# Shared and routed products of a vision tower's expert layer as single f32 products, with output sums in buffers of their own

## The chip, the cores and the metric

The kernel runs on one core of a Trainium2 chip, as one launch. The metric is the time of that launch on the device in microseconds (us). In the text TensorE, VectorE, ScalarE, GpSimd and SyncE are the core's engines; the rows call them PE (and PEld for the loading of its weights), DVE, ACT, POOL and SP (SPq for the DMA queue that SyncE issues to).

## The reference

A batch of 64 images of 3 x 224 x 224 pixels goes through one layer of a vision tower. Each 16 x 16 patch is projected to 192 numbers; with a class token that makes 197 tokens an image, 12,608 in all. A state-space mixer along the tokens is added. The part that the change touches is the expert layer behind it:

```python
def _L0_ffn_ref(x, router_w, w_gate, w_up, w_down, ws_gate, ws_up, ws_down, sg_w, sg_b):
    probs = jax.nn.softmax(x @ router_w, axis=-1)
    gates, idx = jax.lax.top_k(probs, TOPK_ROUTED)
    gates = gates / jnp.sum(gates, axis=-1, keepdims=True)
    ...
    g = jax.nn.silu(jnp.einsum('bsd,edh->bseh', x, w_gate))
    u = jnp.einsum('bsd,edh->bseh', x, w_up)
    expert_out = jnp.einsum('bseh,ehd->bsed', g * u, w_down)
    routed = jnp.einsum('bse,bsed->bsd', dense_g, expert_out)
    shared = jax.nn.silu(x @ ws_gate) * (x @ ws_up) @ ws_down
    alpha = jax.nn.sigmoid(x @ sg_w + sg_b)
    return alpha * shared + (1.0 - alpha) * routed
...
h = h + _L0_ffn_ref(_layernorm(h, axis=-1), ...)
```

The features are 192, an expert has 192 hidden columns, the shared part 768; each token goes to 2 of 8 experts. Everything is in f32.

## The kernel before

The stages follow one another in the span: embedding and mixer (0 to 280 us), the shared stage (to 732), the routed units (to 1097) and the end stage (to 1217). Each engine has its own program, written out by hand; semaphores join them.

**The shared stage.** The tokens form 25 blocks of 512 (four tiles of 128). A schedule of 25 steps, `PACE = [5, 5, 4] * 8 + [8]`, gives the number of shared chunks in each step; in step p the routing of block p is worked out too and its rows are sent. A chunk is one block times 128 of the 768 hidden columns, so a block has six. 120 chunks (20 blocks) run in these steps; the other 30, of the last five blocks, run in the end stage.

TensorE computes in f32 accuracy with f16 operands. A value x is split into a high f16 part and a low one (x minus the high part). The 192 features of a token take three rows of `xt`: the high part of the first 128, a row with high and low parts of the last 64, and the low part of the first 128. `up(c)` (L1213) makes five f16 products of 512 columns for the gate into `psg` and five for the up part into `psu`. ScalarE's `silu(c)` reads psg, VectorE's `hidden(c)` (L1562) multiplies with psu to f32 `hf`, ScalarE's `high(c)` (L1310) casts it to f16 `hh`, VectorE's `low(c)` (L1571) subtracts to `hl`. `down(c)` (L1225) makes three f16 products of 192 columns for each of four tiles into `pso`, two chunks behind `up`. psg, psu, hf, hh and hl have two buffers each.

Of the next block, GpSimd computes the normalisation (`rstd`), ScalarE writes the normalised rows `xn` and their high part, GpSimd the low part (`x_low`, L1368); then TensorE transposes the rows (L1178, twelve f16 products with the identity), ScalarE copies the result to xt, and TensorE makes the router's 20 f16 products (L1190). GpSimd sends each tile's rows to the two experts chosen, by two indirect DMAs (L1387), eight to a block; it stands in `send(p, 0)`, `send(p, 1)`, `rstd(p+2)`, `send(p, 2)`, `x_low(p+2)`, `send(p, 3)`.

The weights come from one array `w_all` through two stages in SBUF, are scaled and split into `ffn_w_hi` and `ffn_w_lo` by ScalarE and VectorE: four pieces of shared weights ahead of the first chunk, eight of experts during the steps.

**The routed units.** 52 units of 512 rows of one expert. A unit has 15 up products (f16, 512 columns; u_gate, u_up, u_short), silu, `unit_h` and h1 on VectorE, casts and subtractions into `h0h`, `h0l`, `h1s`, 20 down products (L1756), then `y_out` scales the result on ScalarE (L1781) and VectorE (L1859) into one of six `unit_yu` buffers, and GpSimd sends the rows to `parts` by four indirect DMAs (L1816).

**The end stage** (`finish`, L1890). SyncE loads for each of 25 blocks the two routed contributions of its tokens into a ring of five buffers, GpSimd adds the pair, VectorE's `combine` (L2057) adds it to the sums in place, SyncE stores the buffer. On SyncE, `load(b)` stands behind `store(b - 3)` and waits until `store(b - 5)` has landed. Beside this run the 30 late chunks, with the same code as in the shared stage. `combine` of the first blocks stands on VectorE behind the hidden values of the seventh late chunk (`FIRST_COMBINED = 6`).

Of the kernel before, what the change touches and what calls it, by code (L numbers as in the profile page):

```python
# [14 lines left out]
F32 = mybir.dt.float32  # L15
F16 = mybir.dt.float16
# [52 lines left out]
W_SHARED = 4 * HS + NSH * D  # L69
W_EXPERT = 4 * HE + 2 * D  # L70
W_COLS = W_SHARED + E * W_EXPERT
# [812 lines left out]
def weight_pieces():  # L884

    cuts = [n * W_SHARED // 4 for n in range(4)] + [W_SHARED + e * W_EXPERT for e in range(E + 1)]
    return [(lo, hi - lo) for lo, hi in zip(cuts, cuts[1:])]


def load_weights(queue, io, weights, n):  # L890

    at, width = weight_pieces()[n]
    queue.dma_start(weights["stage"][n % 2][:, 0:width], io["w_all"][:, at:at + width]).then_inc(weights["in"][n % 2], 16)
# [18 lines left out]
def feed_forward(nc, io, embedded, mixing, sums, row_out, weights, resid, cls, routed, parts, out, consts):  # L912

    with ExitStack() as ctx:
        t = {"w": [ctx.enter_context(nc.sbuf_tensor(f"ffn_w_{n}", [128, W_COLS], F16)) for n in ("hi", "lo")],
             "ident": consts["ident"],
             "units": ctx.enter_context(nc.sbuf_tensor("units", [128, 2, NU], U32)),
             "expert": ctx.enter_context(nc.sbuf_tensor("expert", [128, NU], F32)),
             "pairs": ctx.enter_context(nc.sbuf_tensor("pairs", [128, 1], U32)),
             "xt": [ctx.enter_context(nc.sbuf_tensor(f"xt{i}", [128, 3, BT], F16)) for i in range(XR)],  # L920
# [3 lines left out]
                ("g_ps", "u_ps", "sg_ready", "hf_ready", "hh_ready", "hl_ready", "down",  # L924
# [55 lines left out]
def shared_weights(t):  # L980

    w = t["w"]
    wa = [x[:, 0:2 * HS].rearrange("p (k h) -> p k h", k=2) for x in w]
    wb = [x[:, 2 * HS:4 * HS].rearrange("p (k h) -> p k h", k=2) for x in w]
    wd = [x[:, 4 * HS:W_SHARED].rearrange("p (m d) -> p m d", m=NSH) for x in w]
    return wa, wb, wd
# [28 lines left out]
def shared_expert(nc, io, outer, sems, t, mixing, row_out, weights, resid, cls, routed, out, consts):  # L1015


    with ExitStack() as ctx:
# [6 lines left out]
        w, ident = t["w"], t["ident"]  # L1025
        wa, wb, wd = shared_weights(t)
        xt, alpha = t["xt"], t["alpha"]
        wr = [sb(f"wr_{n}", [128, 2, E + 1], F16) for n in ("hi", "lo")]
        wrf, tri, ids, ctab = (consts[n] for n in ("w_r", "tri", "ids", "ctab"))
# [12 lines left out]
        pieces = weight_pieces()  # L1042
# [3 lines left out]
        FIRST_STAGED, STAGES_FROM = 4, 6  # L1046

        def staged_at(p):

            n = p - STAGES_FROM + FIRST_STAGED  # L1050
            return n if FIRST_STAGED <= n < len(pieces) else None
# [45 lines left out]
        hf = [sb(f"hf{i}", [128, BT]) for i in range(2)]  # L1097
        hh = [sb(f"hh{i}", [128, BT], F16) for i in range(2)]
        hl = [sb(f"hl{i}", [128, BT], F16) for i in range(2)]
# [5 lines left out]
        px16 = [psx[:, i].bitcast(F16) for i in range(2)]  # L1105

        names = ("class_in", "oh_ready", "rank_ps", "slots_ready", "last_block",
                 "carried", "table", "fill_ready", "fillers", "near", "stage_hi", "stage_lo", "wrf_hi", "wr_ready", "memsets",
# [3 lines left out]
        s.update((name, sems[name]) for name in ("g_ps", "u_ps", "sg_ready", "hf_ready", "hh_ready", "hl_ready", "down",  # L1112
# [17 lines left out]
        def sync(sp):  # L1130
# [7 lines left out]
            def stage_in(n):  # L1138
                if n >= 2:
                    sp.wait_ge(s["stage_lo"], n - 1)  # L1140
                load_weights(sp, io, weights, n)
# [7 lines left out]
            stage_in(2)  # L1149
            stage_in(3)  # L1150
            for b in range(NBLK - 2):
# [4 lines left out]
                if staged_at(b + 1):  # L1156
                    stage_in(staged_at(b + 1))
# [19 lines left out]
        def tensor(pe):  # L1177
            def transposes(b, nt):  # L1178

                pe.wait_ge(s["xlo_ready"], b + 1)  # L1180
                for c in range(3):
                    if c == 2 and b:
                        pe.wait_ge(s["ranks_read"], b)
                    for t in range(nt):
                        o = px16[c // 2][:, (c % 2) * BT + t * 128:(c % 2) * BT + (t + 1) * 128]
                        last = nc.tensor.transpose(o, xs[b % NR][:, t, c * 128:(c + 1) * 128], ident[:])
# [1037 lines left out]
```

## Time and profile before

| | us |
|---|---|
| median of three runs | 1221.39 |
| lowest and highest | 1218.24, 1221.78 |
| the profiled execution | 1218.68 |
| its span | 1216.6 |

| engine | busy us | share of the span |
|---|---|---|
| TensorE products | 1034.0 | 85% |
| VectorE | 868.6 | 71% |
| GpSimd | 636.5 | 52% |
| ScalarE | 557.1 | 46% |

The profile is of one execution. An engine's share is a mean over stages that differ, so each stage is read by itself. In a timeline a row is one instruction or some of one kind in a row; the length runs from the first start to the last end, and since products are pipelined, the time that one costs is read from start to start. What stands in brackets at a row's end is the idle time of the engine before it and what ended it; "issue" is time in which it waited for nothing that the profile shows, "remote" a wait whose releaser the records don't name.

### The profile page before, as it was taken

How to read it: one execution, taken by the hardware profiler on the slowest of the kernel's cores; microseconds unless marked ns; L12 is line 12 of the kernel's file. 1: busy time of each engine (PE TensorE's matmuls, PEld its weight loads, DVE VectorE, ACT ScalarE, POOL GpSimd, SP SyncE). 2: the span in 40 equal slices, each digit the busy share in tenths (PEclk: the TensorE clock that was granted, in tenths of full speed). 3: DMA queues.
4: the chain of work that ended last, by engine and by line, in shares of the span. 5: the costliest groups of instructions: out<-in, count | busy, mean ns of one | idle time of the engine just before them, and what ended most of it. 6: DMA issues, size and time to landing. Idle time of an engine off the chain costs nothing. (4 is left out here: it accounts for less than half of the span.)

```text
span 1216.6 us, 24220 instructions
## 1 busy us (share of the span) xinstructions
PE 1034.0 (85%) x7867; PEld 715.1 (59%) x7868; DVE 868.6 (71%) x2631; ACT 557.1 (46%) x1047; POOL 636.5 (52%) x637
## 2 busy tenths in 40 slices
PE   5989996895999989999999977778777777769884
PEld 5988885893666656566666644444444444436543
DVE  6999675776887888887888665466665666555776
ACT  1245433575555555655555423344444444343321
POOL 0235122004777767777777622456665566654453
PEclk9999998997999999999999999899999999989997
DMA  8778877682232232322223263445555454513996
GB/s 307 269 261 278 282 240 194 159 201 75 70 98 95 80 111 89 117 70 68 70 74 104 99 205 79 99 116 110 125 112 118 107 123 117 125 46 134 314 323 211
DMA packets 192771, 178.63 MB, mean 147 GB/s; under 512 B 127050, under 2 KB 156942, under 8 KB 192650
## 3 DMA queue, kind: packets, MB, share of 16 engines
q1 hardware_dynamic: 158402, 127.47, 38.2%
q0 software_dynamic: 19488, 39.17, 9.2%
q10 hardware_dynamic: 14760, 10.46, 2.7%
q8 instruction: 67, 1.10, 0.4%
q14 instruction: 54, 0.44, 0.1%
HBM read 90.78 MB, written 66.93 MB: 130 GB/s over the span
## 5 line engine op out<-in xcount | busy, mean ns | idle before, releaser
L1816 POOL DMA_INDIRECT parts<-unit_yu,unit_token x208 | 215.5, 1036 | 160.8 <-DVE unit_yu L1859 108.7
L1387 POOL DMA_INDIRECT routed<-rows_w,slot x198 | 214.3, 1082 | 64.2 <-issue 63.7
L514 PE MATMUL ps<-w,sums 128*98 128x192 f32 x768 | 146.0, 334 | 2.0 <-DVE sums L653 2.0
L1568 DVE SCALAR_TENSOR_TENSOR hf<-psu,sg 128x512 f32<-128x512 f32 x120 | 82.9, 690 | 78.5 <-PE psu L1221 34.0
L1308 ACT ACTIVATE sg<-psg 128x512 f32<-128x512 f32 x120 | 71.8, 598 | 141.0 <-PE psg L1221 90.9
L1236 PE MATMUL pso<-ffn_w_hi,hh 128*128 128x192 f16 x480 | 118.8, 247 | 17.3 <-DVE hl L1573 12.4
L514 PEld LDWEIGHTS ps<-w,sums 128*98 128x98 f32 x768 | 120.4, 168 | 9.8 <-DVE sums L653 2.3
L1221 PE MATMUL psg<-xt,ffn_w_hi 128*128 128x512 f16 x360 | 119.0, 385 | 1.0 <-issue 0.8
L1236 PE MATMUL pso<-ffn_w_hi,hl 128*128 128x192 f16 x480 | 118.6, 247 | 0.0
L1236 PE MATMUL pso<-ffn_w_lo,hh 128*128 128x192 f16 x480 | 118.5, 247 | 0.0
L445 POOL TENSOR_TENSOR e_rs<-e_ve,mhalf 98x8 f32<-98x8 f32 x16 | 50.3, 3145 | 129.0 <-DVE e_ve L690 122.5
L1221 PE MATMUL psu<-xt,ffn_w_hi 128*128 128x512 f16 x360 | 117.6, 381 | 0.0
L1781 ACT ACTIVATE unit_yu<-u_out,unit_gates 128x192 f32<-128x192 f32 x104 | 38.0, 417 | 146.5 <-remote 95.5
L1756 PE MATMUL u_out<-ffn_w_hi,unit_h0h 128*128 x208 | 52.3, 251 | 55.2 <-DVE unit_yu L1859 55.2
L393 ACT ACTIVATE u<-sums,e_nb,e_rs 98x192 f32<-98x192 f32 x124 | 56.1, 534 | 80.0 <-POOL e_nb L447 65.7
L1221 PE MATMUL psg<-xt,ffn_w_lo 128*128 128x512 f16 x240 | 92.1, 384 | 0.2
L1221 PE MATMUL psu<-xt,ffn_w_lo 128*128 128x512 f16 x240 | 91.3, 380 | 0.4 <-issue 0.4
L1573 DVE TENSOR_TENSOR hl<-hf,hh 128x512 f16<-128x512 f32 x120 | 90.5, 754 | 0.3 <-ACT hh L1314 0.3
L1859 DVE TENSOR_SCALAR unit_yu<-u_out,unit_gates 128x192 f32<-128x192 f32 x104 | 38.6, 413 | 69.0 <-remote 62.3
L1740 PE MATMUL u_gate<-unit_xtu,ffn_w_hi 128*128 128x512 f16 x156 | 53.8, 400 | 33.2 <-DVE stage L1872 19.7
L1314 ACT CAST hh<-hf 128x512 f16<-128x512 f32 x120 | 73.6, 613 | 8.8 <-DVE hf L1568 4.8
L2028 POOL TENSOR_TENSOR end_part<-end_part 128x768 f32<-128x768 f32 (+1 forms) x25 | 47.1, 1885 | 53.9 <-DMA end_part<-parts 53.9
(237 smaller groups left out, 2725.1 us busy)
## 6 DMA issues: line engine op xcount, KB each, us to landing
sums<-in_xa_dram SPq DMA_DIRECT2D x48, 392.0 KB, 5.9
sums<-in_xb_dram SPq DMA_DIRECT2D x48, 392.0 KB, 6.8
end_part<-parts SPq DMA_DIRECT2D x48, 384.0 KB, 5.1
resid<-sums ACTq DMA_DIRECT2D x32, 294.0 KB
hin<-resid SPq DMA_DIRECT2D x48, 192.0 KB
out_dram<-end_part SPq DMA_DIRECT2D x48, 192.0 KB, 3.6
stage<-in_w_all_dram SPq DMA_DIRECT2D x8, 576.0 KB
routed<-stage SPq DMA_DIRECT2D x11, 392.0 KB
```

The source lines that it names most:

```text
L393: last = nc.scalar.activation(u[0:HALF, n % 2, GI * g + n // 2], h[g % NH][:, n // 2, n % 2], ACT.Identity, bias=nb[g % NH][:, n], scale=r ...
L514: nc.tensor.matmul(out, xa[(C * g + c) % NSLOT][:, t], w32[:, c], start=(plain and c == 0 and k == 0), stop=False, skip_group_check=True)
L1221: last = nc.tensor.matmul(ps[:, m % 2], wt[:, k, cols], xt[b % XR][:, x], start=(a == 0), stop=(a == 4))
L1236: last = nc.tensor.matmul(o, hx[m % 2][:, ts], wd[k][:, m], start=(a == 0 and m == 0 and t % 2 == 0), stop=(a == 2 and m == NSH - 1), skip ...
L1308: nc.scalar.activation(sg[c % 2][:], psg[:, c % 2], ACT.Silu, scale=1.0 / SCALE).then_inc(s["sg_ready"], 1)
L1314: nc.scalar.copy(hh[c % 2][:], hf[c % 2][:]).then_inc(s["hh_ready"], 1)
L1387: nc.gpsimd.indirect_dma_start(out=routed[:, :], out_offset=bass.IndirectOffsetOnAxis(ap=slot[q][:, k, t:t + 1], axis=0), in_=rows_w[q][:, ...
L1568: nc.vector.scalar_tensor_tensor(out=hf[i][:], in0=psu[:, i], scalar=1.0 / SCALE, in1=sg[i][:], op0=ALU.mult, op1=ALU.mult).then_inc(s["hf ...
L1573: nc.vector.tensor_tensor(hl[c % 2][:], hf[c % 2][:], hh[c % 2][:], ALU.subtract).then_inc(s["hl_ready"], 1)
L1740: last = nc.tensor.matmul(ps[:], w[part][:, bass.ds(col + off, 128)], x[:, c], start=(m == 0), stop=(m == 4))
L1756: last = nc.tensor.matmul(o, h[q][:, k * 128:(k + 1) * 128], w[part][:, bass.ds(col + off, D)], start=(m == 0 and k % 2 == 0), stop=(m == ...
L1816: nc.gpsimd.indirect_dma_start(out=parts[:, :], out_offset=bass.IndirectOffsetOnAxis(ap=token[r][:, k:k + 1], axis=0), in_=y[r][:, k, :], ...
```

## The change

Five things change together.

1. **Shared chunks in f32.** The shared weights stay in f32 (`ffn_w_shared`, loaded by three DMAs without a stage, in the order of the chunks). xt is f32: the first 128 features of the 512 tokens in 512 columns, the last 64 in 256 columns, tokens 0 to 255 on rows 0 to 63 and 256 to 511 on rows 64 to 127. `up_products` makes two full products and four halves of 256 columns; the halves of a pair use different rows. Before the second pair TensorE waits for the counts of the first (`half_ps`). One count, `gu_ps`, tells ScalarE and VectorE that gate and up are there. hf has three buffers (`HF`) and goes into four f32 down products; `high` and `low` are gone.
2. **Transposes and router in f32.** The transposes read xn itself, so TensorE waits for `xn_ready` in place of `xlo_ready`; the router has 8 products in place of 20, with a wait for its own `rest_ps`.
3. **Routed down products in f32.** Eight f32 products in place of 20 f16 ones; two casts on ScalarE and two subtractions on VectorE go. The f32 down weights are loaded by one DMA of 1.57 MB in step 2. The up products of the units stay as they are, and with them the f16 rows and GpSimd's x_low.
4. **Weight staging.** Only the up weights of the experts go through the stages; the first two stages are loaded ahead.
5. **End stage.** The sums go to three buffers of their own (`total`, in the xt buffers of blocks 17 to 19). SyncE issues the loads of five blocks first; then `load(b)` waits for the sum of block b - 5 alone, and `store(b - 5)` stands behind it. VectorE waits, before it writes a sum, until the store three blocks back has landed. The late chunks use the f32 products too.

On TensorE in the shared stage, a chunk before: five products into psg, five into psu, then three down products for each of four tiles (the first five of the twelve are shown). `hf_ready` and `hl_ready` are counts from VectorE.

```order
L1221 MATMUL psg<-xt,ffn_w_hi 128x512 [waits hf_ready]
L1221 MATMUL psg<-xt,ffn_w_lo 128x512
L1221 MATMUL psg<-xt,ffn_w_hi 128x512 x2
L1221 MATMUL psg<-xt,ffn_w_lo 128x512
L1221 MATMUL psu<-xt,ffn_w_hi 128x512
L1221 MATMUL psu<-xt,ffn_w_lo 128x512
L1221 MATMUL psu<-xt,ffn_w_hi 128x512 x2
L1221 MATMUL psu<-xt,ffn_w_lo 128x512
L1236 MATMUL pso<-ffn_w_hi,hh 128x192 [waits hl_ready]
L1236 MATMUL pso<-ffn_w_lo,hh 128x192
L1236 MATMUL pso<-ffn_w_hi,hl 128x192
```

The same chunk in the changed kernel:

```order
L990 MATMUL psg<-xt,ffn_w_shared 128x256 [waits hf_ready]
L990 MATMUL psu<-xt,ffn_w_shared 128x256
L996 MATMUL psg<-xt,ffn_w_shared 128x512
L996 MATMUL psu<-xt,ffn_w_shared 128x512
L990 MATMUL psg<-xt,ffn_w_shared 128x256 [waits half_ps]
L990 MATMUL psu<-xt,ffn_w_shared 128x256
L1251 MATMUL pso<-ffn_w_shared,hf 128x192 [waits hf_ready]
L1251 MATMUL pso<-ffn_w_shared,hf 128x192 x3
```

22 instructions have become 10, and one wait has come in, for TensorE's own count.

On SyncE, the beginning of the end stage before; a block's load is two DMAs `end_part<-parts`, its store two DMAs to `out_dram`.

```order
L1943 DMA end_part<-parts 128x768 [waits r_turn,r_sent3,r_sent4,r_sent2,r_sent5,r_sent1,r_sent0]
L1943 DMA end_part<-parts 128x768 x5
L1954 DMA out_dram<-end_part 64x768 [waits e_all_added]
L1954 DMA out_dram<-end_part 64x768
L1943 DMA end_part<-parts 128x768 x2
L1954 DMA out_dram<-end_part 64x768 [waits e_all_added]
L1954 DMA out_dram<-end_part 64x768
```

And in the changed kernel, where the sums stand in xt:

```order
L1910 DMA end_part<-parts 128x768 [waits r_turn,r_sent3,r_sent4,r_sent2,r_sent5,r_sent1,r_sent0]
L1910 DMA end_part<-parts 128x768 x9
L1910 DMA end_part<-parts 128x768 [waits e_all_added]
L1910 DMA end_part<-parts 128x768
L1920 DMA out_dram<-xt 64x768 x2
```

Five blocks' loads stand ahead of the first wait where three did, and a load stands ahead of the store that had stood ahead of it.

The diff, cut to its core (`down(i, q)` is that of the routed units; what follows it is the end stage, SyncE's loop and VectorE's `combine`):

```diff
+def up_products(nc, pe, half_ps, c, gate, up, wa, wb, x, n):
+    def half(k, i, start):
+        rows, m = slice(64 * i, 64 * i + 64), min(n - 256 * i, 256)
+        return nc.tensor.matmul((gate, up)[k][:, 256 * i:256 * i + m], wb[rows, k], x[rows, BT:BT + m],
+                                start=start, stop=not start, skip_group_check=True)
+    half(0, 0, True).then_inc(half_ps, 1)
+    half(1, 1, True).then_inc(half_ps, 1)
+    for k, o in enumerate((gate, up)):
+        nc.tensor.matmul(o[:, 0:n], wa[:, k], x[:, 0:n], start=False, stop=False, skip_group_check=True)
+    pe.wait_ge(half_ps, 2 * c + 2)
+    half(0, 1, False)
+    return half(1, 0, False)
...
             def transposes(b, nt):
-                pe.wait_ge(s["xlo_ready"], b + 1)
+                pe.wait_ge(s["xn_ready"], b + 1)
...
             def up(c):
...
-                    prods = ((wa[0], 0), (wa[1], 0), (wa[0], 2), (wb[0], 1), (wb[1], 1))
-                    for a, (wt, x) in enumerate(prods):
-                        last = nc.tensor.matmul(ps[:, m % 2], wt[:, k, cols], xt[b % XR][:, x],
-                                                start=(a == 0), stop=(a == 4))
-                    last.then_inc(s[done], 1)
+                up_products(nc, pe, s["half_ps"], c, psg[:, m % 2], psu[:, m % 2], wa[:, m], wb[:, m], xt[b % XR], BT).then_inc(s["gu_ps"], 1)
             def down(c):
-                pe.wait_ge(s["hl_ready"], c + 1)
+                pe.wait_ge(s["hf_ready"], c + 1)
...
-                    prods = ((hh, 0), (hh, 1), (hl, 0))
...
+                    last = nc.tensor.matmul(o, hf[c % HF][:, t * 128:(t + 1) * 128], wd[:, m],
+                                            start=(m == 0 and t % 2 == 0), stop=(m == NSH - 1), skip_group_check=True)
...
             def hidden(c):
                 i = c % 2
                 dve.wait_ge(s["sg_ready"], c + 1)
-                dve.wait_ge(s["u_ps"], c + 1)
-                if c >= 2:
-                    dve.wait_ge(s["hl_ready"], c - 1)
...
+                if c >= HF:
+                    dve.wait_ge(s["down"], c - HF + 1)
+                nc.vector.tensor_tensor(hf[c % HF][:], psu[:, i], sg[i][:], ALU.mult).then_inc(s["hf_ready"], 1)
-            def low(c):
...
             def down(i, q):
...
-                pe.wait_ge(s["h0l_ready"], i + 1)
-                pe.wait_ge(s["h1l_ready"], i + 1)
+                pe.wait_ge(s["h0_ready"], i + 1)
+                pe.wait_ge(s["h1_ready"], i + 1)
...
+                    nc.tensor.matmul(o, h0[q][:, rows], wd[:, bass.ds(col, D)], start=(k % 2 == 0), stop=False,
+                                     skip_group_check=True)
+                    last = nc.tensor.matmul(o, h1[q][0:H1, rows], wd[0:H1, bass.ds(col + D, D)], start=False, stop=True,
+                                            skip_group_check=True)
...
-            for b in range(NBLK):
-                if b >= BEHIND:
-                    store(b - BEHIND)
+            for b in range(NBLK + RING):
                 if b >= RING:
-                    sp.wait_ge(stored[(b - RING) % BEHIND], 32 * ((b - RING) // BEHIND + 1))
-                load(b)
...
+                    sp.wait_ge(all_added, b - RING + 1)
+                if b < NBLK:
+                    load(b)
+                if b >= RING:
+                    store(b - RING)
...
             def combine(b):
...
+                if b >= OUT:
+                    dve.wait_ge(stored[b % OUT], 32 * (b // OUT))
```

## Rows read from the trace of the kernel before

**Rows 1.** Stretches: length, engines' busy time (count), TensorE clock, DMA share, GB/s.

```profile
289.00:732.00 443.00, 421.30 (x3533) 268.81 (x3530) 351.30 (x1379) 238.70 (x442) 305.99 (x343) 0.99 0.31 94
```

**Rows 2.** TensorE timeline, shared stage: start, length, engine, line, operation, count.

```profile
397.50 0.38 PE L1221 MATMUL psg<-xt,ffn_w_hi 128*128 128x512 f16 x1
...
399.66 0.25 PE L1236 MATMUL pso<-ffn_w_hi,hh 128*128 128x192 f16 x1
...
400.65 0.17 PE L1198 MATMUL psx<-wr_hi,xt 128*128 128x9 f16 x1
...
401.15 0.38 PE L1221 MATMUL psg<-xt,ffn_w_hi 128*128 128x512 f16 x1
```

**Rows 3.** TensorE timeline, embedding, f32 products of 192 columns.

```profile
99.93 1.14 PE L514 MATMUL ps<-w,sums 128*98 128x192 f32 x6
100.91 0.25 PE L520 MATMUL ps<-w_of,esb 128*98 128x192 f16 x1
```

**Rows 4.** TensorE timeline, convolution, f32 products in pairs.

```profile
254.81 0.57 PE L825 MATMUL conv<-toeplitz,u 99*64 99x196 f32 x4
255.19 0.36 PE L829 MATMUL conv<-toeplitz,u 98*64 98x98 f32 x3
```

**Rows 5.** TensorE timeline, embedding, f32 products of 112 columns.

```profile
114.85 0.67 PE L487 MATMUL ps<-u 64*120 64x112 f32 x4
```

**Rows 6.** GpSimd groups, 300 to 700: busy, mean ns, idle before, releaser.

```profile
L1387 POOL DMA_INDIRECT routed<-rows_w,slot x190 | 206.0, 1084 | 61.5 <-issue 61.1 <-DMA routed<-stage 0.3
...
L1371 POOL TENSOR_TENSOR rows_w<-xn,rows_w 128x256 f16<-128x256 f32 (+1 forms) x23 | 20.0, 868 | 11.7 <-ACT rows_w L1287 10.1 <-issue 1.5
L1385 POOL TENSOR_TENSOR carry<-eps 128x1 f32<-128x1 f32 x23 | 6.8, 296 | 15.1 <-DVE slot L1519 14.9
...
L1359 POOL TENSOR_TENSOR ve<-mv,eps 128x4 f32<-128x4 f32 (+1 forms) x23 | 4.8, 210 | 13.8 <-DVE mv L1438 12.7 <-issue 1.0
```

**Rows 7.** ScalarE timeline, then its waits, 300 to 700 (total, times, longest).

```profile
404.45 0.60 ACT L1308 ACTIVATE sg<-psg 128x512 f32<-128x512 f32 x1 [3.41 <-remote]
...
ACT sg L1308 <- remote: 35.8, 9, 4.9
```

**Rows 8.** Timeline of two routed units, then the page's group of sends.

```profile
887.39 0.73 ACT L1781 ACTIVATE unit_yu<-u_out,unit_gates 128x192 f32<-128x192 f32 x2 [4.78 <-remote]
...
895.28 0.25 PE L1756 MATMUL u_out<-ffn_w_lo,unit_h1s 128*128 x1
...
898.54 0.97 POOL L1816 DMA_INDIRECT parts<-unit_yu,unit_token  x1 [0.31 <-issue]
...
900.86 0.73 ACT L1781 ACTIVATE unit_yu<-u_out,unit_gates 128x192 f32<-128x192 f32 x2 [4.82 <-remote]
...
L1816 POOL DMA_INDIRECT parts<-unit_yu,unit_token x208 | 215.5, 1036 | 160.8 <-DVE unit_yu L1859 108.7
```

**Rows 9.** Timeline of ScalarE and TensorE, head of the shared stage.

```profile
281.07 1.86 ACT L1279 ACTIVATE xn<-sums,nb,rs 128x192 f32<-128x192 f32 x4 [5.52 <-POOL nb L1366]
...
285.80 1.44 PE L1186 MATMUL psx<-ident,rows_w 128*128 128x128 f16 x12 [14.44 <-POOL rows_w L1372]
```

**Rows 10.** Timeline of SyncE and TensorE, first unit; page, DMA issues.

```profile
719.58 1.58 SPq L1715 DMA_TRANSPOSE unit_xtu<-routed  x1
...
731.88 0.39 PE L1740 MATMUL u_gate<-unit_xtu,ffn_w_hi 128*128 128x512 f16 x1 [0.62 <-issue]
...
end_part<-parts SPq DMA_DIRECT2D x48, 384.0 KB, 5.1
```

**Rows 11.** Table of stretches of the end stage, then its timeline.

```profile
1115.00:1120.00 5.00, 5.00 (x34) 2.88 (x32) 3.14 (x5) 1.54 (x3) 3.88 (x2) 1.00 0.02 8
...
1125.00:1205.00 80.00, 65.97 (x458) 40.52 (x456) 60.00 (x77) 22.95 (x43) 40.42 (x21) 0.97 0.94 316
...
1120.58 1.18 SPq L1954 DMA_DIRECT2D out_dram<-end_part  x2
...
1205.69 1.89 DVE L2044 TENSOR_TENSOR end_hl<-stage,end_hh 128x384 f16<-128x384 f32 x1
```

More of the change, by code:

```diff
@@ L1148, in sync @@
             sp.dma_start(t["class"][:], cls[0:1].to_broadcast([128, D])).then_inc(s["class_in"], 16)
-            stage_in(2)
-            stage_in(3)
+            for i, (first, last) in enumerate(((0, 1), (1, 2), (2, NSH))):
+                cols = slice(first * W_CHUNK, last * W_CHUNK)
+                sp.dma_start(t["w_shared"][:, cols], io["w_all"][:, cols]).then_inc(s[f"w_in{i}"], 16)
             for b in range(NBLK - 2):
@@ L1178, in transposes @@
             def transposes(b, nt):
-                pe.wait_ge(s["xlo_ready"], b + 1)
[L1181 to L1186, printed above, removed]
-                    if c:
-                        last.then_inc(s["xt_ps"], 1)
+                pe.wait_ge(s["xn_ready"], b + 1)
+                if b:
+                    pe.wait_ge(s["xt_0"], b)
+                for t in range(nt):
+                    last = nc.tensor.matmul(psx[:, 0, t * 128:(t + 1) * 128], xn[:, t, 0:128], ident[:], start=True, stop=True)
+                last.then_inc(s["xt_ps"], 1)
+                if b:
+                    pe.wait_ge(s["ranks_read"], b)
+                for t in range(nt):
+                    o = psx[64 * (t // 2):64 * (t // 2) + 64, 1, t % 2 * 128:(t % 2 + 1) * 128]
+                    last = nc.tensor.matmul(o, xn[:, t, 128:D], ident[:], start=True, stop=True)
+                last.then_inc(s["xt_ps"], 1)
             def router(b, nt):
@@ L1610, in body @@
                         read_ranks(p, tiles(p))
-                    if c:
-                        low(c - 1)
                     if c % NSH == 1 and c > NSH:
                         token_out(c // NSH - 1)
-                    if i == 0 and p and staged_at(p - 1):
+                    if i == 0 and p and staged_at(p - 1) is not None:
                         stage_low(staged_at(p - 1))
@@ L1633, in vector @@
             schedule(body)
-            low(NSH * NOW - 1)
             token_out(NOW - 1)
@@ L2096, in build @@
         consts = load_constants(nc, io, outer)
-        weights = {"stage": [outer.enter_context(nc.sbuf_tensor(f"stage{i}", [128, W_EXPERT], F32)) for i in range(2)],
+        weights = {"stage": [outer.enter_context(nc.sbuf_tensor(f"stage{i}", [128, W_STAGE], F32)) for i in range(2)],
                    "in": [outer.enter_context(nc.semaphore(f"stage_in{i}")) for i in range(2)]}
@@ L2197, in layout @@
         add_columns(np.concatenate([wg[:, 0:128], wu[:, 0:128], wg[:, 128:HE], wu[:, 128:HE]], 1))
+    for e in range(E):
         add_columns(g["ffn_w_down"][e])
```

289 lines of the change are left out of this document (107 added, 182 removed).

## The prediction

> **What bounds the kernel now.** I read the table of stretches first, then one chunk on the TensorE timeline, then GpSimd's groups, then the places where one stage hands over to the next.
>
> The shared stage, 289 to 732 us of the span, holds 443 of the 1216.6 us, and TensorE is busy for 421.30 of them, VectorE for 351.30, GpSimd for 305.99, ScalarE for 238.70 [rows 1]. TensorE bounds it. One chunk there, 10 up products and 12 down products, runs back to back from 397.50 to 400.65: 3.15 us [rows 2]. A step of the schedule carries 4.8 chunks on average (120 in 25), and 190 scatter sends in 400 us, 8 to a block, are 23.75 blocks, so a step is 400 / 23.75 = 16.84 us [rows 6]. Of it 4.8 x 3.15 = 15.12 us is chunks; the other 1.72 us is transposes, router and ranks.
>
> GpSimd is next. Its only waits for others in these 400 us are 14.9 (slot numbers), 12.7 (mean and variance) and 10.1 (the f16 rows from ScalarE), 37.7 together; the 61.1 us between sends stand as "issue", waiting for nothing [rows 6]. Without the 37.7 a step would still take (400 - 37.7) / 23.75 = **15.25 us** on GpSimd, which the change does not relieve.
>
> In the routed stage two units repeat every 900.86 - 887.39 = 13.47 us [rows 8]. The last down product starts at 895.28, but ScalarE's read of its result starts only at 900.86, after 4.82 us of "remote" idle: the count from TensorE is seen only when the row of eight sends, the last at 898.54, is through [rows 8]. The stage hangs on the sends and on that late count, not on TensorE. The same lateness stands in the shared stage: ScalarE's read of psg starts at 404.45 after 3.41 us, although the chunk that began at 401.15 has its five gate products done some 1.3 us later; ScalarE has nine such waits, 35.8 us, in 400 [rows 2, 7].
>
> The end stage is a stream of loads and stores: 0.94 of the DMA engines busy at 316 GB/s from 1125 to 1205, but 0.02 and 8 GB/s from 1115 to 1120, when only three blocks had been asked for and the next load stood behind the store of block 0 at 1120.58 [rows 11].
>
> **The f32 products.** Six f32 products of 192 columns take 100.91 - 99.93 = 0.98 us, 0.163 each [rows 3]; the f16 product of 192 columns takes 0.99 / 12 = 0.083 [rows 2]. So f32 costs two f16 passes, where the kernel before spends three. These f32 rows have 98 stationary columns; four with 120 take 0.67 from first start to last end, at most 0.17 each for 112 columns [rows 5], less than four passes of 112 x 0.42 ns = 0.19, so I carry two passes over to 128.
>
> An f16 product of 512 columns takes (400.65 - 397.50 - 0.99) / 10 = 0.216 us, f32 therefore 0.43, its half of 256 columns 0.216. The new chunk has two full products, 0.86, and four halves. The halves go in pairs that use different rows of the array. The nearest row is the convolution, whose products of 196 columns go in pairs on different columns: four in 0.38, 0.19 a pair [rows 4], against 0.163 x 196/192 = 0.167 for one alone, so pairs there overlap almost wholly. By it two pairs cost 0.48; one after another 0.86. Down: 4 x 0.163 = 0.65. **A chunk is 2.0 to 2.4 us** instead of 3.15, and a step of TensorE 4.8 x (2.0 to 2.4) + 1.72 = 11.3 to 13.2. For the 1.72 I take no change: fewer instructions, more passes each, the router with one more wait on its own result.
>
> The Trainium skill (TensorE: Matmul & The Clock Gate, Part 3) says that products on different row groups start within 4 ns of each other; by that the chunk is at the lower end, 2.0, and the total the same, because GpSimd decides. No row of before shows row groups.
>
> VectorE loses the subtraction for hl, ScalarE the cast to hh; both were below TensorE [rows 1], and this shortens the path from up to down. The new wait inside a chunk, for half_ps, is TensorE waiting for its own count: behind it stand two halves, the down products and the next block's transposes, and ScalarE, which now has one count for gate and up, waits for it all. If the count comes in time it costs some tens of ns under the full products; late as ScalarE saw it, 35.8 us in 400 or 1.5 a step [rows 7], up to twice that where more counts are late. Then TensorE's step is 12.8 to 16.2, still under 16.84.
>
> So a step falls to between GpSimd's 15.25 and 16.84. GpSimd's waits come from VectorE and ScalarE work that runs one step ahead of the products; I let half of the 1.59 us go: 0.8 a step over 25 steps, **-20 us**, bounds 0 and -40.
>
> **Head of the shared stage.** Before, the first transposes start at 285.80, released by GpSimd's low part, though ScalarE's normalised rows were complete at 281.07 + 1.86 = 282.93 [rows 9]. Now they wait for these rows only, so 2.9 us goes from the path; wider copies and the weight load give some back. **-2**, bounds 0 and -3.
>
> **Handover to the routed units.** The first load for a unit is issued at 719.58, and the first gate product starts at 731.88, behind the last chunks [rows 10]. A load of the end stage lands 5.1 us after issue [rows 10], so the tokens are there at about 725 and the chunks, which no send disturbs any more, are then done. **-7**, bounds 0 and -12.
>
> **Routed units.** The down products shrink from 20 x 0.083 = 1.65 to 8 x 0.163 = 1.30 us, and two casts and two subtractions go. All this ended at 895.53 for a result read at 900.86 [rows 8]. I count **0**. The 1.57 MB of f32 down weights load during the shared stage, whose DMA share is 0.31 [rows 1]: nothing.
>
> **End.** All five loads now go out first, so the 5.5 us hole at 1115 to 1120.6 fills [rows 11]. Behind the last load stood VectorE's subtraction (1.89 us from 1205.69), the last down products and the last sums; the faster chunks are ready before the last load, which saves by estimate half of the 10.9 us from there to the end of the span. VectorE now waits for the store three blocks back before it writes a sum, with the next hidden chunks queued behind it and TensorE behind these; a store stands behind at most two loads, 1.57 MB or 5 us at 316 GB/s, which the loads already asked for cover: 0, up to +5 if not. **-10**, bounds -5 and -12.
>
> **Sum.** The profiled execution took 1218.68 us, 2.1 outside its span and 2.7 under the median of 1221.39; I sum against it: 1218.7 - 20 - 2 - 7 - 0 - 10 = **1180**. Own range: 1218.7 - 5 = 1214 to 1218.7 - 40 - 3 - 12 - 12 = 1152.
>
> **Rivals.**
>
> *TensorE's own waits keep the step.* Each chunk waits for half_ps; if this count is late through most of the eight sends (8 x (206.0 + 61.5) / 190 = 11 of 16.84 us [rows 6]), TensorE stands instead of working ahead, and the step stays at about 16.8. For: ScalarE's 3.41 us waits lie in exactly such rows of sends. Against: TensorE then has 3.6 us of slack. No gain in the shared stage: 1218.7 - 19 = 1200.
>
> *The alternate wait of the routed units goes.* With fewer counts and no casts between, the result could be seen before the sends are through. The pair of units then falls towards its eight sends, 8 x (215.5 + 160.8 - 108.7) / 208 = 10.3 us [rows 8], by 3; of 26 pairs some 20, -60: **1120**. For: the engines are done 5 us before. Against: nothing in the change touches sends or counts of that product.
>
> *f32 with 128 stationary columns costs four passes* (slower). A full product is then 0.86 and the chunk 2 x 0.86 + 2 x 0.43 + 4 x 0.33 = 3.9 us against 3.15: 0.75 x 120 = +90, with the end stage still as long as its loads; 1218.7 + 90 - 9 = **1300**. It decides from a full product above 0.70 us, where 4.5 of them make 3.15. For: no row here has 128 columns at full speed. Against: 98 and 120 columns show two [rows 3, 5]. The Trainium skill (FP8 and Floating Point Precision, TensorE Precision Notes) says the same as this rival, "True FP32: 4 passes through PE array"; the trace differs, with 0.163 us for 192 columns against 0.083 for f16, and I go by the trace.
>
> **How the numbers follow.** Forecast 0.60 (1180); TensorE's own waits 0.19 (1200); routed wait gone 0.13 (1120); four passes 0.05 (1300); gains that cancel 0.03. About 0.3%, 3.7 us, can be told from no change here. Faster: 0.60 + 0.19 + 0.13 = 0.92; same 0.03; slower 0.05. The range runs from 1140, below the forecast's own end with part of the routed gain, to 1212: it leaves out the four passes, the cancelling and most of the routed case, about 0.18.
>
> **What would show it.** Full products 0.43 us apart and chunks of 2.0 to 2.4 on TensorE; TensorE's busy share in the shared stage down by a fifth while GpSimd's waits for others halve and a step takes 16.0; transposes at about 283, the first gate product near 725 less what was gained before; routed pairs still 13.5; no hole in the DMA share of the end stage. The prediction is wrong if TensorE's idle time before the second pair of halves adds up to over 3.5 us a step, if GpSimd's own work grows, or if the pair of units is no longer 13.5 us.

## The result, and the profile after

The changed kernel takes 1479.56 us (median of 10, 1476.2 to 1484.87) against 1221.59 for the kernel before: 1.2106 times as long, 95% interval 1.2067 to 1.2145. The forecast was 1180 with a range of 1140 to 1212, a chance of 0.05 for slower, and 1300 for the rival that came nearest. The profiled execution has a span of 1479.0 us, 262.4 more than before.

Where these 262.4 us lie is read from the first product of each stage. Up to the first unit's gate product the span grows from 731.88 to 950.34, by 218.5. The routed stage, to the first gate product of the end stage, grows from 365.4 to 386.3, by 20.9; the end stage from 119.3 to 142.4, by 23.1.

The table of stretches of the kernel after, by the same columns as [rows 1]:

```profile
289.00:950.00 661.00, 657.84 (x3279) 391.98 (x3279) 267.25 (x1241) 163.65 (x320) 279.79 (x343) 0.98 0.20 62
950.00:1336.00 386.00, 383.09 (x1616) 200.80 (x1615) 142.68 (x418) 98.90 (x206) 199.44 (x209) 0.99 0.44 101
1336.00:1479.00 143.00, 137.37 (x590) 76.00 (x590) 53.05 (x77) 18.01 (x32) 49.41 (x31) 0.98 0.64 206
```

TensorE is busy for 657.84 of 661 us, then 383.09 of 386, then 137.37 of 143. VectorE (third time in the row) and ScalarE (fourth) have far less to do than before, as the change meant them to, and it is worth nothing: everything waits for TensorE. GpSimd, which the forecast took for the next bound, stands and waits. Its groups from 300 to 900 of the kernel after, with what its idle time waited for, against [rows 6]:

```profile
L1383 POOL DMA_INDIRECT routed<-rows_w,slot x188 | 188.9, 1005 | 66.7 <-issue 66.4 <-DMA routed<-stage 0.3
...
L1367 POOL TENSOR_TENSOR rows_w<-xn,rows_w 128x256 f16<-128x256 f32 (+1 forms) x23 | 15.4, 672 | 151.8 <-ACT rows_w L1299 151.8
L1355 POOL TENSOR_TENSOR ve<-mv,eps 128x4 f32<-128x4 f32 (+1 forms) x23 | 4.7, 203 | 70.8 <-DVE mv L1432 70.7
...
L1381 POOL TENSOR_TENSOR carry<-eps 128x1 f32<-128x1 f32 x23 | 4.3, 188 | 39.9 <-DVE slot L1511 38.8
```

In 600 us it sent 188 times, 23.5 blocks, so a step is 25.5 us where it was 16.84. The reason stands in the TensorE timeline, one chunk of the kernel after (408.82 to 413.49), with transposes ahead of it and the router behind it:

```profile
407.24 1.05 PE L1196 MATMUL psx<-ident_f,xn 128*128 128x128 f32 x8
...
408.82 0.48 PE L990 MATMUL psg<-xt,ffn_w_shared 64*128 64x256 f32 x1
408.82 0.48 PE L990 MATMUL psu<-xt,ffn_w_shared 64*128 64x256 f32 x1
409.14 0.38 PE L990 MATMUL psg<-xt,ffn_w_shared 64*128 64x256 f32 x1
409.14 0.38 PE L990 MATMUL psu<-xt,ffn_w_shared 64*128 64x256 f32 x1
409.45 1.13 PE L996 MATMUL psg<-xt,ffn_w_shared 128*128 128x512 f32 x2
410.41 1.02 PE L996 MATMUL psu<-xt,ffn_w_shared 128*128 128x512 f32 x2
411.36 0.48 PE L990 MATMUL psg<-xt,ffn_w_shared 64*128 64x256 f32 x1
411.37 0.48 PE L990 MATMUL psu<-xt,ffn_w_shared 64*128 64x256 f32 x1
411.68 0.38 PE L990 MATMUL psg<-xt,ffn_w_shared 64*128 64x256 f32 x1
411.69 0.38 PE L990 MATMUL psu<-xt,ffn_w_shared 64*128 64x256 f32 x1
412.00 1.57 PE L1251 MATMUL pso<-ffn_w_shared,hf 128*128 128x192 f32 x8
413.49 0.61 PE L1213 MATMUL psx<-wrf,xt 64*128 64x9 f32 x4
...
416.09 1.13 PE L996 MATMUL psg<-xt,ffn_w_shared 128*128 128x512 f32 x2
```

The code issues ten products for the chunk; the trace has 20 records. **Every f32 product stands in the trace as two records.** A full product, two records, takes 0.955 us (411.36 - 409.45 for two), 4.4 times the f16 product's 0.216; a down product 1.49 / 4 = 0.373, 4.5 times 0.083; a pair of halves, one of the gate and one of the up part, 0.63 (409.45 - 408.82). The chunk is 413.49 - 408.82 = 4.67 us against 3.15.

The trace of before had shown it. The program of the kernel before issues three f32 instructions in a row where [rows 3] count six:

```
L514 MATMUL ps<-w,sums 98x192 x3
```

and its page has 768 records of this line, for 384 instructions (128 groups of 98 patches, three each). So the 0.98 us of [rows 3] are three products, 0.327 each: 3.9 f16 passes, not two.

The three stages follow. Up to the units: 120 chunks x 1.52 us = 182; the f32 transposes take 408.82 - 407.24 = 1.58 us against 0.67 before, from this row to the chunk at 397.50,

```profile
396.83 0.83 PE L1186 MATMUL psx<-ident,rows_w 128*128 128x128 f16 x12
```

and the router 413.49 to 416.09 less the 0.63 of a pair of halves in it, 1.97 against 0.50, together 2.4 us x 25 blocks = 60; less 19 us of idle time (22 before, 3 now), and less 5.6 for transposes that start at 280.16 in place of 285.80. The sum is 217, measured 218.5. In the routed stage a unit has become TensorE's own time, 7.31 us from 1123.65 to 1130.96; the f32 down products take 4.07 of it (1130.96 - 1126.89) where 20 f16 ones took 1.65, and the result is read at once (timelines of TensorE and ScalarE, to be held against [rows 8]):

```profile
1123.12 0.59 PE L1731 MATMUL u_out<-ffn_w_down,stage 64*128 x2
1123.65 0.39 PE L1716 MATMUL u_gate<-unit_xtu,ffn_w_hi 128*128 128x512 f16 x1
...
1126.89 0.49 PE L1729 MATMUL u_out<-ffn_w_down,unit_h 128*128 x2
...
1130.96 0.39 PE L1716 MATMUL u_gate<-unit_xtu,ffn_w_hi 128*128 128x512 f16 x1
...
1123.75 0.73 ACT L1755 ACTIVATE unit_yu<-u_out,unit_gates 128x192 f32<-128x192 f32 x2 [3.38 <-PE u_out L1731]
```

The late count, 4.8 us in [rows 8], is gone here, and it is no gain. In the end stage the 30 late chunks, 24 of 4.67 us and the six of 384 tokens some 4 us each, keep TensorE busy for 137.37 of 143 us; its last row starts at 1472.23, and behind it stand the last sums and the last store.

### The profile page after: what moved, and what is told of

It is laid out like the page before. It is cut to its first block and busy times, and to the rows that moved or that the text cites. A ratio compares the mean times of both kernels' runs of the same rounds, so it can differ in the third digit from the quotient of the medians.

```text
span 1479.0 us, 22437 instructions
## 1 busy us (share of the span) xinstructions
PE 1422.6 (96%) x7365; PEld 895.0 (61%) x7366; DVE 681.8 (46%) x2372; ACT 405.1 (27%) x788; POOL 592.2 (40%) x637
## 5 line engine op out<-in xcount | busy, mean ns | idle before, releaser
L1559 DVE TENSOR_TENSOR hf<-psu,sg 128x512 f32<-128x512 f32 x120 | 82.9, 691 | 377.6 <-ACT sg L1318 369.3
L1251 PE MATMUL pso<-ffn_w_shared,hf 128*128 128x192 f32 x960 | 187.3, 338 | 0.0
L1251 PEld LDWEIGHTS pso<-ffn_w_shared,hf 128*128 128x128 f32 x960 | 153.0, 190 | 32.0 <-issue 32.0
L990 PE MATMUL psg<-xt,ffn_w_shared 64*128 64x256 f32 x480 | 169.6, 434 | 0.0
L990 PE MATMUL psu<-xt,ffn_w_shared 64*128 64x256 f32 x480 | 169.1, 433 | 0.0
L990 PEld LDWEIGHTS psg<-xt,ffn_w_shared 64*128 64x128 f32 x480 | 72.1, 188 | 115.9 <-issue 101.2
L996 PE MATMUL psg<-xt,ffn_w_shared 128*128 128x512 f32 x240 | 139.8, 665 | 0.0
L996 PE MATMUL psu<-xt,ffn_w_shared 128*128 128x512 f32 x240 | 128.8, 619 | 0.0
L1731 PE MATMUL u_out<-ffn_w_down,stage 64*128 x416 | 124.2, 379 | 0.0
L1729 PE MATMUL u_out<-ffn_w_down,unit_h 128*128 x416 | 119.2, 369 | 1.2 <-DVE unit_yu L1828 1.2
```

The source lines that it names most:

```text
L990: return nc.tensor.matmul((gate, up)[k][:, 256 * i:256 * i + m], wb[rows, k], x[rows, BT:BT + m], start=start, stop=not start, skip_group_ ...
L996: nc.tensor.matmul(o[:, 0:n], wa[:, k], x[:, 0:n], start=False, stop=False, skip_group_check=True)
L1251: last = nc.tensor.matmul(o, hf[c % HF][:, t * 128:(t + 1) * 128], wd[:, m], start=(m == 0 and t % 2 == 0), stop=(m == NSH - 1), skip_grou ...
L1559: nc.vector.tensor_tensor(hf[c % HF][:], psu[:, i], sg[i][:], ALU.mult).then_inc(s["hf_ready"], 1)
L1729: nc.tensor.matmul(o, h0[q][:, rows], wd[:, bass.ds(col, D)], start=(k % 2 == 0), stop=False, skip_group_check=True)
L1731: last = nc.tensor.matmul(o, h1[q][0:H1, rows], wd[0:H1, bass.ds(col + D, D)], start=False, stop=True, skip_group_check=True)
```

## The experiments

The theory after this reading: the f32 products alone made the kernel slow. The rivals: TensorE's waits for its own counts, and the loading of 128 f32 columns of weights. For the first there is little room in the changed kernel itself: from 289 to 950 its TensorE has one wait in the list of waits (total, times, longest), in the router,

```profile
PE psx L1213 <- remote: 3.2, 1, 3.2
```

and none for the chunks' own counts. Nine kernels were run; the chips differ by some 2% in what the kernel before takes on them, so ratios to the kernel before on the same chip are compared.

**Half the passes (two_pass).** The first kernel keeps everything of the changed one but the passes of the shared, late and routed products; transposes and router stay f32 (`high_words` is the f16 view of a tile's upper half-words):

```diff
+def two_passes(nc, o, w, x, start, stop):
+    w, x = high_words(w), high_words(x)
+    nc.tensor.matmul(o, w, x, start=start, stop=False, skip_group_check=True)
+    return nc.tensor.matmul(o, w, x, start=False, stop=stop, skip_group_check=True)
...
-        nc.tensor.matmul(o[:, 0:n], wa[:, k], x[:, 0:n], start=False, stop=False, skip_group_check=True)
+        two_passes(nc, o[:, 0:n], wa[:, k], x[:, 0:n], False, False)
```

> Each f32 product of the shared, late and routed parts is replaced by two f16 products of the same shape on the upper half-words of the same operands, so the hidden values and the result are not those of the layer; transposes, router and all waits stay. Theory: an f32 product takes the time of four f16 passes or somewhat more, and that alone makes the changed kernel slow. Then a chunk costs 2.0 to 2.4 us in place of 4.67, TensorE is no longer busy all the time, and the rest of the prediction's working is put to the test: 1180 to 1205 us. Rival, TensorE is held by its waits for its own counts (two to a chunk's halves): these waits are all still there, so the time stays above 1400.

Measured: 1268.92 us, 1.022 of before (1.012 to 1.032). The first gate product of a unit comes at 767.6 in place of 950.3, the end stage takes 99 us in place of 142. So the passes are what the change costs, and the rival by itself would have left the time above 1400. But the time is not the 1180 to 1205 of the prediction's sum either. The waits of TensorE from 289 to 770 in two_pass (total, times, longest):

```profile
PE psg L994 <- remote: 23.3, 16, 3.0
PE psx L1224 <- remote: 15.4, 10, 2.1
```

These are the two waits for own counts: ahead of the second pair of halves, and in the router. From 300 to 700 the granted clock is 0.89, where it was 1.00 in this stage before.

**The same with the routed part left in f32 (two_pass_shared).** The edit is the former without its part in the routed down products.

> As two_pass, but the routed down products stay f32 (the shared and late chunks alone are replaced, so the result is not that of the layer). Theory, each f32 product costs what its own passes cost: the shared and end stages are as in two_pass, a routed unit stays at 7.31 us against 6.7, so 52 x 0.6 = 30 us more than two_pass, 1210 to 1235. Rival, the routed stage is slow only because the stages before it hand over late: the same time as two_pass.

Measured: 1253.45 us, 1.006 (1.002 to 1.011). Against the changed kernel's 1.211, the passes of the shared and late chunks are worth a fifth of the time. The theory's second half fell: with the f32 down products, a unit stays at TensorE's 7.31 us and full clock (1.00 from 800 to 1100), and the kernel is 15 us, 1.2%, *faster* than with half their passes (1253.45 against 1268.92). In two_pass the units run at a granted clock of 0.87, and TensorE stands idle for VectorE's h1 (waits from 800 to 1100):

```profile
PE u_gate L1727 <- DVE stage L1854: 50.5, 11, 5.2
```

In two_pass_shared it has no wait in this stretch and is busy for all of its 300 us.

**Order of the routed down products (sorted_down).**

```diff
-                for k in range(NT):
+                for part in range(2):
+                    for k in range(NT):
...
+                        if part == 0:
+                            nc.tensor.matmul(o, h0[q][:, rows], wd[:, bass.ds(col, D)], start=(k % 2 == 0), stop=False,
+                                             skip_group_check=True)
+                        else:
+                            last = nc.tensor.matmul(o, h1[q][0:H1, rows], wd[0:H1, bass.ds(col + D, D)], start=False, stop=True,
+                                                    skip_group_check=True)
```

> The changed kernel with the eight routed down products in another order: the four with 128 rows of h0, then the four with 64 rows of h1, in place of alternating. Theory A, a record of 192 columns costs 0.26 us there instead of 0.186 as in the shared down products because weights of 128 and of 64 rows alternate: the eight fall from 4.17 to 3.0 us, a unit from 7.31 to about 6.2, so up to 52 x 1.1 = 57 us less, 1420 to 1450. Theory B, the 0.26 belongs to the products themselves: no change, 1479.

Measured: 1470.85 us, 1.185 (1.173 to 1.197). Theory A holds for the products, in the timeline of TensorE in sorted_down:

```profile
1120.37 1.46 PE L1731 MATMUL u_out<-ffn_w_down,unit_h 128*128 x8
1121.76 1.56 PE L1734 MATMUL u_out<-ffn_w_down,stage 64*128 x8
1123.26 0.39 PE L1716 MATMUL u_gate<-unit_xtu,ffn_w_hi 128*128 128x512 f16 x1
```

The eight take 2.89 us in place of 4.07. The new order also parts the two products that go into one output region, but that is not the price: in the kernel before, five f16 products in a row go into one region in 0.41 us (893.72 to 894.13), 0.082 each. The gain is less than 57 us: the routed stage takes 366.4 us (946.7 to 1313.1) against 386.3, 20 less, since TensorE has idle time again, as at 1132.66, where 3.19 us end with VectorE's h1. With cheaper down products the stage is back at the 365 us of before.

**Fewer stationary columns (cols96).**

```diff
-        nc.tensor.matmul(o[:, 0:n], wa[:, k], x[:, 0:n], start=False, stop=False, skip_group_check=True)
+        nc.tensor.matmul(o[0:96, 0:n], wa[:, k, 0:96], x[:, 0:n], start=False, stop=False, skip_group_check=True)
```

> The changed kernel with 96 of the 128 hidden columns of each shared chunk as stationary columns of the up products; a quarter of the hidden values is left out, the down products have 96 rows. Theory, the time goes by the moving columns and the passes: a full product stays at 0.95 us, a chunk at 4.67, the kernel within 1% of 1479. Rival, loading 128 f32 columns of weights is what makes the products longer than four f16 passes (0.95 against 0.86 us): a full product falls to 0.87 and a pair of halves from 0.31 to 0.24 each, the chunk to about 4.2, 150 x 0.45 = 68 us less, 1410.

Measured: 1485.27 us, 1.191 (1.177 to 1.205). The TensorE timeline of cols96, from a chunk's first halves to its next:

```profile
503.60 0.45 PE L990 MATMUL psg<-xt,ffn_w_shared 64*96 64x256 f32 x1
...
504.20 1.10 PE L996 MATMUL psg<-xt,ffn_w_shared 128*96 128x512 f32 x2
505.14 1.02 PE L996 MATMUL psu<-xt,ffn_w_shared 128*96 128x512 f32 x2
506.09 0.45 PE L990 MATMUL psg<-xt,ffn_w_shared 64*96 64x256 f32 x1
```

A full product takes 0.945 us, a pair of halves 0.60 for two. The rival's 0.87 and 0.48 did not come: a quarter fewer columns of weights is worth 1% of a full product. Why these products take 4.4 passes where the embedding's take 3.9 stays open.

**The end stage by itself (end_only).** The kernel before with the edit of `sync` and `combine` shown in the change.

> The kernel before with the changed end stage alone (five blocks' loads first, a load ahead of the store behind it, sums in three buffers of their own; products as before). The prediction's own term: 5 to 12 us less than before, 1211. In two_pass_shared, with cheaper chunks, this end stage took 98 us against 119.3 before; if the loads and not the chunks bound it, it is 98 here too and the kernel 20 us shorter, 1201. Rival, the 30 late chunks hold it (30 x 3.15 us plus the chain behind the last one): 0 to 5 us less.

Measured: 1216.78 us, 0.9948 (0.9912 to 0.9985): about 6 us faster than before, a small gain clear of zero. The stretches of end_only, against the hole of [rows 11]:

```profile
1115.00:1120.00 5.00, 5.00 (x33) 2.84 (x32) 2.12 (x3) 2.08 (x4) 1.81 (x1) 1.00 0.97 341
1120.00:1125.00 5.00, 5.00 (x40) 3.34 (x39) 4.19 (x5) 1.24 (x3) 4.56 (x3) 1.00 0.80 320
1125.00:1205.00 80.00, 71.95 (x500) 44.16 (x498) 77.10 (x87) 25.18 (x47) 45.58 (x23) 0.98 0.88 304
```

The hole is filled. The stage takes 1212.1 - 1103.1 = 109.0 us against 119.3, 10.3 less, of which the routed stage gave back some in this execution (372 us against 365.4). VectorE is now busy for 77.10 of 80 us, with f16 halves still to make; in two_pass_shared, without them, the stage takes 98. Of the versions that compute the layer, this is the one that beats both kernels.

**A wait for its own count in the kernel before (own_wait).**

```diff
                     for a, (wt, x) in enumerate(prods):
+                        if k == 1 and a == 4:
+                            pe.wait_ge(s["g_ps"], c + 1)
```

> The kernel before with one wait added in each of the 120 chunks of the shared stage: TensorE waits for its own count of the gate products ahead of the last product of the up part. Theory C: this count comes some 3 us late in most rows of sends, as ScalarE saw it and as two_pass shows ahead of the second pair of halves, and the idle time is followed by products at half the clock; 25 steps x (3 to 5) us = 75 to 125 us more than before, 1295 to 1345. Rival D: the count is late for other engines only, TensorE reads its own in time: within 5 us of before.

Measured: 1227.95 us, 1.002 (0.998 to 1.006): no cost that can be told. Theory C fell in this form, and so did D's reason: the waits come late, but little. TensorE's waits from 289 to 735 in own_wait:

```profile
PE psu L1223 <- remote: 10.6, 8, 2.2
PE pso L1238 <- DVE hl L1575: 7.6, 7, 4.3
PE psu L1223 <- PE psg L1223: 4.5, 10, 0.6
PE psu L1223 <- issue: 3.6, 4, 1.7
```

About 19 us of such waits (the three rows of psu), and the granted clock stays at 1.00 from 300 to 700. The first unit starts at 738.8, 7.8 us later than in end_only on the same chip, and the time of the whole kernel shows none of it. So one such wait to a chunk costs little in this kernel.

**Half the passes without the chunk's own wait (two_pass_no_wait).**

```diff
-        rows, m = slice(64 * i, 64 * i + 64), min(n - 256 * i, 256)
+        rows, m = slice(0, 128), min(n - 256 * i, 256)
...
-    pe.wait_ge(half_ps, 2 * c + 2)
```

> As two_pass, but the four halves of a chunk run over all 128 rows, so that they need no order against one another and TensorE no wait for its own count; the result is not that of the layer. A pair of halves then costs 0.43 us in place of 0.34, a chunk 2.4. Theory C (the wait for the own count and the clock that falls behind it ate what the cheaper products give): the shared stage falls under the 443 us of before and the kernel to 0.96 to 0.98 of before. Rival D (any idle time of TensorE lowers the clock, whatever it waits for, and the stage is held by the row of sends): the shared stage stays at 440 to 480 us as in two_pass and the kernel at 1.00 to 1.03 of before.

Measured: 1260.61 us, 1.028 (1.022 to 1.033), the number of rival D, with a clock of 0.91 from 300 to 700. The wait that is left is the router's, and it has grown to 29.9 us in 13 waits, from 15.4 in 10. In the timeline of TensorE in two_pass_no_wait:

```profile
506.09 1.06 PE L1229 MATMUL psx<-wrf,xt 128*128 128x9 f32 x8
509.76 0.61 PE L1223 MATMUL psx<-wrf,xt 64*128 64x9 f32 x4 [2.61 <-remote]
510.30 0.39 PE L994 MATMUL psg<-xt,ffn_w_shared 128*128 128x256 f16 x1
...
511.13 0.63 PE L994 MATMUL psg<-xt,ffn_w_shared 128*128 128x512 f16 x1
511.56 0.63 PE L995 MATMUL psg<-xt,ffn_w_shared 128*128 128x512 f16 x1
```

The wait ends after 2.61 us of idle time, and behind it a product of 512 columns takes 0.43 us instead of 0.22, until about 513.5. The granted clock from 509.8 to 513.2 is 0.57, against 1.00 in the next: TensorE runs at 1.2 and not 2.4 GHz for most of it. The two stretches in the same kernel:

```profile
509.80:513.20 3.40, 3.40 (x14) 1.91 (x15) 1.25 (x4) 0.00 (x0) 2.24 (x4) 0.57 0.09 30
513.70:517.00 3.30, 3.30 (x31) 2.63 (x30) 2.42 (x13) 3.09 (x7) 0.00 (x0) 1.00 0.03 9
```

**No own wait at all (two_pass_free), and two counts (two_pass_two_counts).**

```diff
-                    rows = slice(64 * (t // 2), 64 * (t // 2) + 64)
-                    return nc.tensor.matmul(of(t), xt[b % XR][rows, BT + t % 2 * 128:BT + (t % 2 + 1) * 128], wr[rows, 1],
+                    return nc.tensor.matmul(of(t), xt[b % XR][:, BT + t % 2 * 128:BT + (t % 2 + 1) * 128], wr_half[:, t // 2],
...
-                pe.wait_ge(s["rest_ps"], 2 * b + 2)
```

The second kernel puts the gate's products ahead of the up part's, with a count of its own for ScalarE.

> As two_pass_no_wait, and the router's last-feature products run over all 128 rows too, against weights whose other half is zero (the router's values stay those of the layer, the chunks' do not); TensorE now waits for none of its own counts. In two_pass_no_wait the router's own wait took 29.9 us in 13 waits of the stage, and products ran at half their speed for 3 to 4 us behind each. Theory E (these waits, with the clock behind them, hold the step): the shared stage falls from some 470 us by 30 to 60, the kernel to 0.97 to 1.00 of before. Rival F (the step is a chain from TensorE's chunk through ScalarE's silu and rows to GpSimd, and TensorE idles in it for others): the stage stays within 15 us of two_pass_no_wait, 1.02 to 1.03 of before.

> As two_pass_free, with the gate's four products ahead of the up part's and a count of their own for ScalarE, as the kernel before has it, in place of the one count behind both. Theory F in its form for the count (silu waits for the up products too, and the normalised rows and with them GpSimd stand behind it in ScalarE's order): a further 10 to 40 us less than two_pass_free. Theory E: no more than 5 us from two_pass_free.

Measured: 1199.51 us, 0.983 (0.974 to 0.992), and 1191.87, 0.973 (0.963 to 0.983). Theory E holds: without the router's wait the first unit starts at 703.7 in place of 764.6, and the clock is back at 0.99. With it falls rival D's reason for the run before, that the row of sends holds the stage. The separate count gives no more that can be told; the intervals overlap. Here are the groups of GpSimd from 300 to 650 in two_pass_free, then the same stretch in the table of stretches, two_pass_free first and the kernel before second:

```profile
L1396 POOL DMA_INDIRECT routed<-rows_w,slot x177 | 179.6, 1015 | 56.7 <-issue 56.4
...
L1380 POOL TENSOR_TENSOR rows_w<-xn,rows_w 128x256 f16<-128x256 f32 x22 | 16.5, 748 | 11.3 <-ACT rows_w L1312 9.3 <-issue 1.9
L1394 POOL TENSOR_TENSOR carry<-eps 128x1 f32<-128x1 f32 x22 | 4.9, 221 | 4.7 <-DVE slot L1524 3.9 <-issue 0.3
L1368 POOL TENSOR_TENSOR ve<-mv,eps 128x4 f32<-128x4 f32 x22 | 4.7, 213 | 17.4 <-DVE mv L1445 17.2
...
300.00:650.00 350.00, 337.17 (x2854) 255.85 (x2851) 233.51 (x1094) 145.07 (x286) 256.78 (x310) 1.00 0.28 90
300.00:650.00 350.00, 337.23 (x2885) 216.80 (x2883) 285.75 (x1120) 197.09 (x366) 259.42 (x289) 1.00 0.28 85
```

These 350 us hold 177 sends, 22.1 blocks, 15.8 us a step. GpSimd waits for others for 30.4 of them (17.2, 9.3 and 3.9), and TensorE is busy for 337 us, as long as in the kernel before. This kernel is not a version to use, since its chunks compute something else. It comes near to what the change would have been worth had f32 cost two passes and the order needed no own waits, but not quite there: its transposes and its router are still f32, and its halves run over all rows.

No kernel with f32 products as they are and without the own waits was run. In the changed kernel these waits come to 3.2 us up to the units, so at four passes there is little to gain from it.

## Why the prediction was wrong

**The step that failed** is the price of the f32 product: "Six f32 products of 192 columns take 100.91 - 99.93 = 0.98 us, 0.163 each [rows 3] ... So f32 costs two f16 passes". Six is the count of records, and a product has two. It is three products of 0.327, and in the new chunk 0.955 for 512 columns. The four-pass rival, with its sentence from the Trainium skill (FP8 and Floating Point Precision, TensorE Precision Notes: "True FP32: 4 passes through PE array"), was the right one: the traces of before and after, read by instructions, agree with it at 3.9 to 4.5 f16 passes for 192 and 512 columns. I had given it 0.05, on a reading of [rows 3, 5] that counted records on both sides. Its own condition, a full product above 0.70 us, was met at 0.955.

**That rival was mis-sized too**, 1300 for 1480. Its chunk of 3.9 us measured 4.67, 0.77 x 120 = 92 us more: a full product is 0.955 and not 0.86, a pair of halves 0.63 and not 0.43, a down product 0.373 and not 0.33. The halves do overlap, and by estimate (half of a full product for each) a third of the time of two in a row is saved, but not "almost wholly". It left out the transposes and the router ("For the 1.72 I take no change"): 60 us. It counted the routed down products at nothing, as the forecast did; at 4.07 us a unit they cost 21 us. And the end stage, "still as long as its loads", is TensorE's: 23 us.

**GpSimd as the next bound** gave the right number for the wrong reason. In two_pass_free, with half the passes and without own waits, the step is 15.8 us (forecast 16.0, floor 15.25), and the first unit starts at 703.7 against the 702.9 that follow from -2, -20 and -7. But TensorE's busy share, which was to fall by a fifth, is that of before (337 of 350 us), and GpSimd's waits for others, which were to halve, are 30.4 us against 31.9. TensorE's own step is 15.3 us there and not 11.3 to 13.2: 4.8 chunks of 2.49 (511.81 to 514.30), 1.60 for transposes and 1.73 for the router, where the forecast took 1.72 for both. What holds that step was not settled. The parts differ too: the transposes start 6.7 us earlier than before (279.12, forecast 2), and from the first load to the first unit 3.2 us are gained (694.66 to 703.73 in place of 719.58 to 731.88, forecast 7). That the sum came out is luck.

**TensorE's own waits** were rated a rival of 0.19 for the chunk's wait alone, and the router's was passed over as "one more wait on its own result". At half the passes the two together cost some 4% (1.022 to 0.983, on two chips), about 48 us, more than the 20 the rival took away: the waits themselves come to 38.7 us in two_pass (23.3 and 15.4), and products behind such a wait run at half the clock, a term that stood nowhere in the sum. The chunk's wait by itself was not separated (1.022 with it, 1.028 without): without it the router's wait grew, and a chunk with its halves over all rows is 0.1 us longer (2.49 against 2.39).

**The routed units at 0** missed both ways: up 21 us with four passes, and with two passes 390 us (703.7 to 1094.1) against 365. There the down products of a unit take 2.19 us (902.66 to 904.85 in two_pass_free) and not the 1.30 of the forecast, since rows of 128 and of 64 alternate there too. TensorE is idle for less time than before in this stage, 72 us against 88, but its clock is 0.88 against 0.96. Why was not settled.

**The end at -10** missed as well. With the old chunks it is 10.3 in the stage by itself and 6 in the whole kernel, but the forecast reckoned with faster chunks. With these the stage takes 97.6 us in two_pass_free (1094.1 to 1191.7), 21.7 less than before, past its bound of -12. In the changed kernel the stage is 23 longer.

## What to carry to other kernels

Before a duration is divided by a count from a trace, hold the count against the number of instructions in the program: an f32 product on TensorE is two records here, and two passes read where there are four turned a gain of 40 us into a loss of 258. Three f16 products beat one f32 product wherever TensorE bounds the stage, 0.65 us against 0.955 for 512 columns, and the casts that they need cost nothing here, since the other engines had time for them. What a wait of TensorE for its own count costs has to be read in the kernel at hand: one to a chunk cost nothing that could be told in own_wait, two at half the passes some 4%. Read what the clock does behind such a wait, as well as its length.

## What the runs showed of the hardware that was not expected

- f32 products with 128 and with 64 rows of weights in turn cost more than in groups: 4.07 us against 2.89 for the same eight. With f16 the alternating order is dear too: 16 records in 2.19 us in two_pass_free, 0.137 each, where the f16 product of 192 columns takes 0.083.
- Nine-column f32 products of the router cost about as much as 128-column ones: 16 records in 1.97 us and 8 in 0.98, 0.12 each, so up to 128 columns the number of products and not their columns sets the price there.
- In the routed stage of two_pass_shared, with TensorE busy all the time, ScalarE has no "remote" wait from 800 to 1100 where two_pass has 23, 86 us in all, and the kernel was faster than with half the passes in two_pass: 1253 us against 1269 on the same chip.
- An idle wait of 2.6 us was followed by some 3 us at half clock in two_pass_no_wait, while own_wait had idle times of up to 1.7 us from 300 to 700 at a granted clock of 1.00. Why was not tried.
